# Folding each chunk's states in one step of sixteen matmuls, with other TensorE work placed around the folds in a new order

## The chip, the cores and the metric

The kernel runs on all 8 cores of one Trainium2 chip. Each core takes half of one of the four sequences (256 tokens of 512) and works alone. The metric is the device time of the slowest core, in microseconds (us). Below, "the span" is the time from the first to the last instruction of the profiled core; the device time holds a little more around it.

## The reference

The first half is a selective state space layer, the second a mixture of experts of which every expert is computed and weighed. Cut to what is computed:

```python
x = x + tanh(g_xattn) * ssm(ctx_1024, z=layernorm(x), ...)
x = x + tanh(g_ffn) * moe(layernorm(x), ...)

# ssm, for 512 channels e, 16 states n, step t
u     = silu(conv4(in_proj_w @ ctx) + conv_b)
B, C  = x_proj_w[...] @ u                       # 16 rows each
delta = softplus(dt_proj_w @ (x_proj_w[:16] @ u) + dt_proj_b)
state = state * exp(delta * A) + (delta * u) * B      # 512 x 16, step by step
y     = (sum over n of state * C + D * u) * silu(z)

# moe, 2048 tokens of 512 values, 8 experts of width 128 and a shared one
probs  = softmax(x @ gate_w.T); two best experts, their shares renormalised
down   = x @ wd[e].T + bd[e];   h = gelu(down) * share[e]
out    = sum over e of h @ wu[e].T + shares @ bu + gelu(x @ ws_d.T + bs_d) @ ws_u.T + bs_u
```

## The kernel before

A core holds its 512 channels as four chunks of 128 partitions. The states of a chunk are laid out as four blocks of 32 channels, each block on 128 partitions (32 channels by 4 groups of states) and 1024 columns (4 states of 256 steps). So there are 16 blocks, numbered j, of which chunk c owns 4c to 4c+3. Each block is scanned by VectorE in two halves of 512 columns (L988; 32 halves, numbered h = 2j and 2j+1) and then multiplied by C: on GpSimd for whole blocks (L699), or on VectorE by halves (L994) for blocks 5, 8 and 15. ScalarE makes the decays ahead of each scan (L825).

What the change touches is the step behind it on TensorE, the fold: y of a chunk is the sum over the 16 states. `add_skip` (L1257) first writes D * u of the chunk into the y bank. Then `sum_blocks` adds the weighed blocks: one matmul for each block r and each state column s, with the 128 x 32 matrix `fold` of ones as weights, 256 columns of the block as the moving operand, and the 32 partitions of block r (`quadrants[r]`) of the y bank as the output. That is 4 x 4 = 16 matmuls per chunk, all on line L1263. Each matmul of float32 shows as two MATMUL records in the trace, each with its weight load.

Before the change the fold of chunks 0, 1 and 2 is made in two parts. Part 0 takes blocks 0 and 1 of the chunk, part 1 blocks 2 and 3; in a part the order is state by state and, within a state, one block after the other. Each part waits only for the weighed blocks that it reads. For chunk 3, `last_states` has four parts: blocks 12 and 13; half of block 15; block 14; the other half of block 15.

When the fold of chunk c is done (semaphore `folded`), VectorE makes the gate of the chunk: L1004 multiplies y by the gate, L1008 adds it to x2, which is the input of the experts' layer. A gate stands at a fixed place in VectorE's order: gate 0 after half 18, gate 1 after half 21, gate 2 after half 29 and gate 3 at the end. After gate 1 come the scan of half 22, `start_states` (L977, the start values of chunk 3's states, which GpSimd adds in with L692 before chunk 3 can be scanned), and the scan of half 23.

The other TensorE work in this stretch is:

- `arg` (L1209) and `sum_lead` (L1225): the contribution of the other half of the sequence to the start state. VectorE multiplies 32 units (L968, numbered 0 to 31). Each lead sum waits for two units; the last one, number 15, for unit 31. `sum_lead` also writes 32 partitions per matmul, and takes the four quadrants in turn. ScalarE then copies the sum out, and `pick` (L1238) moves it for `start_states`.
- `down` (L1343): the product of chunk c of x2 with the down weights of expert e, 128 x 128 weights and 256 columns, two matmul records each. It waits for gate c. Those of chunk 0 also wait for their PSUM bank: experts 4 and 5 for lead unit 29, experts 0 and 1 for unit 30, experts 6 and 7 for `start_states` of chunk 3.
- `token_sums` (L1320) waits for gate c (and for chunk 0, for the scan of half 23), `token_squares` (L1327) for ScalarE's squares of x2 (L837). They are small: two matmuls of few columns each.
- `turn` (L1299): transposes of x2; `spread` (L1310): spreads the norm over partitions.

The order of all this on TensorE is a list written out by hand, `order_on_pe`. Nothing reorders it: a step that waits holds all that stands behind it. After the last `token_squares` VectorE does the norm and the choice of experts (L1075 and on), while TensorE goes on with the last down products; then follow the up products (L1398, L1401), and VectorE adds them up (L1137).

Of the kernel before, what the change touches and what calls it, by code (L numbers as in the profile page):

```python
# [18 lines left out]
NW = DM // P  # L19
# [21 lines left out]
BLOCKS = P // BLOCK  # L41
OWN = NS // SUB
# [7 lines left out]
HALVES = 2  # L50
# [16 lines left out]
DU_ON_ACT = {2: 4, 3: 7}  # L67
SUMS_FIRST = True
DOWN_BEFORE_FOLD = 5
DOWN_BEFORE_STATES = 4  # L70
ROWS_FROM = 22
FIRST_MULTIPLIES = {(1, "keep"): (0, 2), (2, "delta"): (2, 3), (2, "suffix"): (3, 4), (2, "du"): (4, 5), (2, "keep"): (5, 6),
                    (3, "delta"): (6, 7), (3, "suffix"): (7, 8), (3, "du"): (8, 9), (3, "keep"): (9, START_AFTER)}
# [129 lines left out]
def order_on_pe():  # L203
    pairs = len(LEADS) // 2
    per_chunk = UNITS // 2
    yield "arg", 0
    yield "du", 0
    yield "arg", 1
    yield "arg", 2
    yield "du", 1  # L210
    yield "arg", 3
    yield "sum", 0
    for m in range(2, pairs):
        if m == DU_ON_PE[3]:
            yield "du", 3
        yield "arg", 2 * m
        if m == DU_ON_PE[2]:
            yield "du", 2
        if (m - 2) % per_chunk == per_chunk - 1:
            yield "pick", (m - 2) // per_chunk  # L220
        yield "arg", 2 * m + 1
        yield "sum", m - 1
        if m == FOLD_FIRST_AT:
            yield "skip", 0
            yield "fold", (0, 0)
            yield "fold", (0, 1)
    yield from (("down", (e, 0)) for e in (4, 5))
    yield "skip", 1
    yield "fold", (1, 0)
    yield "sum", pairs - 1  # L230
    yield "fold", (1, 1)
    yield "pick", NW - 1
    yield from (("down", (e, 0)) for e in (0, 1))
    yield from (("down", (e, 0)) for e in (2, 3))
    yield from (("down", (e, 0)) for e in (6, 7))
    yield "tokens", 0
    yield "squares", 0
    yield from (("down", (e, 1)) for e in range(0, DOWN_BEFORE_FOLD))
    yield "skip", 2
    yield "fold", (2, 0)  # L240
    yield "fold", (2, 1)
    yield from (("down", (e, 1)) for e in range(DOWN_BEFORE_FOLD, 8))
    yield "tokens", 1
    yield "squares", 1
    yield "skip", NW - 1
    yield "states", 0
    yield from (("down", (e, 2)) for e in range(0, DOWN_BEFORE_STATES))
    yield "tokens", 2
    yield "squares", 2
    yield "states", 1  # L250
    yield "states", 2
    yield "states", 3
    yield "turn", 0
    yield "turn", 1
    yield "turn", 2
    yield "tokens", 3
    yield from (("down", (e, 2)) for e in range(DOWN_BEFORE_STATES, 6))
    yield "squares", 3
    yield from (("down", (e, 2)) for e in range(6, 8))
    yield from (("down", (e, 3)) for e in range(0, 1))  # L260
    yield "spread", 0
    yield "turn", 3
    yield from (("down", (e, 3)) for e in range(1, 3))
    yield "spread", 1
    yield from (("down", (e, 3)) for e in range(3, 8))
    yield from (("down", (NX, c)) for c in range(0, NW))
# [47 lines left out]
def halves_weighed(h):  # L314

    return sum(i // HALVES in WEIGHED_ON_DVE for i in range(h))
# [7 lines left out]
def mamba_moe_kernel(nc, xz, xT, ctxT, per_partition, in_wT, dt_wT, dt_b, down_w, down_rows, up_w, up_b, out):  # L324
    bc_dram = nc.dram_tensor("bc_scratch", (2 * NS, HALF), F32, kind="Internal").ap()

    with ExitStack() as ctx:
# [813 lines left out]
        def _(pe):  # L1141
# [114 lines left out]
                pe.wait_ge(h0_ready, 3)  # L1256
                nc.tensor.matmul(ps[:, Y_BANK, 0:HALF], diag_d[:, c, :], u[:, c, HALF:L], start=True, stop=False)  # L1257

            def add_states(c, blocks, parts):

                for s in parts:
                    for r in blocks:
                        last = nc.tensor.matmul(ps[quadrants[r], Y_BANK, 0:HALF], fold[:],  # L1263
                                                block_states(BLOCKS * c + r)[:, s * HALF:(s + 1) * HALF],
                                                start=False, stop=s == OWN - 1)
                return last

            def sum_blocks(c, part):

                last = BLOCKS * c + 2 * (part + 1)  # L1270
                if halves_weighed(HALVES * last) > 0:
                    pe.wait_ge(weighed_dve, halves_weighed(HALVES * last))
                pe.wait_ge(weighed_pool, weighed_until(last, False))
                ins = add_states(c, range(2 * part, 2 * part + 2), range(OWN))
                if part == 1:
                    ins.then_inc(folded, 1)

            def last_states(part):

                c, last = NW - 1, BLOCKS - 1  # L1280
                if part == 0:
                    sum_blocks(c, 0)
                if part == 1:
                    pe.wait_ge(weighed_dve, halves_weighed(N_HALVES - 1))
                    add_states(c, (last,), range(S_HALF))
                if part == 2:
                    pe.wait_ge(weighed_pool, weighed_until(N_BLOCKS - 1, False))
                    add_states(c, (last - 1,), range(OWN))
                if part == 3:
                    pe.wait_ge(weighed_dve, halves_weighed(N_HALVES))  # L1290
                    add_states(c, (last,), range(S_HALF, OWN)).then_inc(folded, 1)

            def transpose_x2(c):
                if c == 0:
# [53 lines left out]
            for what, k in order_on_pe():  # L1348
# [6 lines left out]
                if what == "pick":  # L1355
                    pick_states(k)
                if what == "fold":
                    sum_blocks(*k)
                if what == "skip":
                    add_skip(k)  # L1360
                if what == "states":
                    last_states(k)
                if what == "down":
                    down(*k)
                if what == "tokens":
# [108 lines left out]
```

## Time and profile before

| | us |
|---|---|
| median of 3 runs | 141.37 |
| lowest and highest of the 3 | 141.12, 141.37 |
| the profiled execution, whole | 141.32 |
| its span, slowest core (core 5) | 139.6 |
| spans of the 8 cores | 139.0 to 139.6 |
| TensorE busy, share of the span | 124.4, 89% |
| VectorE busy | 112.7, 81% |
| GpSimd busy | 100.5, 72% |
| ScalarE busy | 84.3, 60% |
| fold matmuls (L1263), records in the trace | 128, in four chunks of 32 |

The shares of busy time are means over stages that differ. VectorE is nearly always busy up to about 92 us and has gaps after it; TensorE has gaps up to about 82 us and hardly any after. The device time of the profiled execution is 1.7 us more than its span, for what lies around the kernel's instructions.

### The profile page before, as it was taken

Reading aid. Unit: us, or ns where it says so; the run is one execution under the profiler, and the core shown is the slowest. Engines: PE = TensorE matmul, PEld = TensorE weight load, DVE = VectorE, ACT = ScalarE, POOL = GpSimd, SP = SyncE. Lnnn points to the kernel's source line nnn. Section 1 sums busy time; section 2 is a strip of 40 time slices with the busy share of each in tenths; the row PEclk is TensorE's granted clock in tenths of the full one; section 3 lists DMA queues with packets and bytes.
Section 4 is the critical chain, followed back from the end, with each engine's and each line's share of the span. In section 5 each row is a group of like instructions: output and inputs, shape, how many; then the busy total and the mean of one; then the engine's idle time right before and its main releaser. Section 6 shows DMA issues by size and latency. Waiting matters only on the chain.

```text
span 139.6 us, 2220 instructions; the slowest of 8 cores (139.0 to 139.6 us)
## 1 busy us (share of the span) xinstructions
PE 124.4 (89%) x724; PEld 67.3 (48%) x724; DVE 112.7 (81%) x190; ACT 84.3 (60%) x177; POOL 100.5 (72%) x81
## 2 busy tenths in 40 slices
PE   6989968879989887985599999999999999999990
PEld 6635504424435223521245445785767788444430
DVE  6009992899999999999999999769990289989872
ACT  3119459988594879999773596469991145431000
POOL 5699977619995999799999999999980027630000
PEclk9999999999999999999999999999999999999999
DMA  3999700489997043898540595000000000000101
GB/s 126 175 291 296 285 3 9 150 129 205 338 274 208 25 89 73 221 272 321 154 80 0 160 343 180 1 0 0 0 5 0 0 2 0 5 0 0 75 0 75
DMA packets 5775, 15.94 MB, mean 114 GB/s; under 512 B 586, under 2 KB 1386, under 8 KB 5124
## 3 DMA queue, kind: packets, MB, share of 16 engines
q1 hardware_dynamic: 5764, 15.80, 40.5%
q8 instruction: 6, 0.10, 0.3%
q14 instruction: 5, 0.04, 0.1%
HBM read 11.05 MB, written 0.56 MB: 83 GB/s over the span
## 4 chain that ended last, share of the span: by engine, by line
PE 45%; DVE 32%; issue 10%; DMA 4%; ACT 4%; SPq 1%; DVEq 1%
PE ps L1343 12%; PE ps L1398 11%; PE ps L1263 8%; DVE lead L968 7%; DVE states L988 7%; DVE u L913 6%; DMA states<-in_ctxT 4%; PE ps L1209 4%; DVE ps L988 3%; DVE z L938 2%; PE ps L1225 2%; DVE states L994 2%; PE ps L1327 1%; PE ps L1401 1%; PE ps L1320 1%
## 5 line engine op out<-in xcount | busy, mean ns | idle before, releaser
L1209 PE MATMUL ps<-diag_a,suffix 128*128 128x512 f32 x64 | 33.6, 625 | 2.8 <-DVE lead L968 1.9
L675 POOL TENSOR_TENSOR states<-dd_own,b_own 128x1024 f32<-128x1024 f32 x12 | 28.1, 2366 | 4.3 <-DMA dd_own<-dd 4.3
L825 ACT ACTIVATE ps<-dd_own,per_p 128x255 f32<-128x255 f32 x64 | 27.9, 468 | 4.1 <-DVE states L988 2.8
L804 ACT ACTIVATE ps<-ps 128x512 f32<-128x512 f32 x32 | 18.6, 585 | 11.8 <-PE ps L1209 11.8
L988 DVE TENSOR_TENSOR_SCAN states<-ps,states 128x512 f32<-128x512 f32 x20 | 24.2, 1208 | 0.0
L699 POOL TENSOR_TENSOR states<-states,c_own 128x1024 f32<-128x1024 f32 x10 | 23.5, 2363 | 0.0
L968 DVE TENSOR_TENSOR lead<-ps,du_t 128x512 f32<-128x512 f32 x32 | 21.4, 671 | 0.3 <-ACT ps L804 0.2
L1343 PE MATMUL ps<-x,w_down 128*128 128x256 f32 x72 | 17.6, 388 | 0.3 <-issue 0.3
L1209 PEld LDWEIGHTS ps<-diag_a,suffix 128*128 128x128 f32 x64 | 10.1, 189 | 12.5 <-issue 11.4
L1398 PE MATMUL ps<-w_up,diag_a 128*128 128x512 f32 x36 | 15.9, 592 | 0.0
L655 POOL TENSOR_TENSOR diag_a<-ident,per_p 128x2048 f32<-128x2048 f32 x4 | 14.3, 3613 | 0.8 <-ACT per_p L727 0.8
L1343 PEld LDWEIGHTS ps<-x,w_down 128*128 128x128 f32 x72 | 13.0, 190 | 2.8 <-issue 1.3
L1225 PEld LDWEIGHTS ps<-lead,b_t 128*32 128x32 f32 x256 | 6.0, 108 | 16.2 <-DVE lead L968 13.2
L1225 PE MATMUL ps<-lead,b_t 128*32 128x128 f32 x256 | 10.3, 278 | 3.9 <-DVE lead L968 3.8
L1137 DVE SCALAR_TENSOR_TENSOR z<-ps,gated_share,z 128x512 f32<-128x512 f32 x16 | 12.0, 749 | 1.5
L913 DVE SCALAR_TENSOR_TENSOR u<-ps,per_p,u 128x511 f32<-128x511 f32 (+2 forms) x12 | 8.2, 744 | 5.6 <-ACT u L731 5.5
L1263 PE MATMUL ps<-states,fold 128*32 128x256 f32 x96 | 10.5, 381 | 0.1
L1398 PEld LDWEIGHTS ps<-w_up,diag_a 128*128 128x128 f32 x36 | 6.8, 190 | 7.7 <-issue 5.7
L675 POOL TENSOR_TENSOR diag_a<-dd_own,b_own 128x1024 f32<-128x1024 f32 x4 | 9.4, 2356 | 0.0
L719 POOL TENSOR_TENSOR diag_a<-diag_a,dd 128x256 f32<-128x256 f32 x9 | 6.3, 733 | 3.9 <-ACT dd L881 2.3
L988 DVE TENSOR_TENSOR_SCAN diag_a<-ps,diag_a 128x512 f32<-128x512 f32 x6 | 7.2, 1219 | 1.7 <-POOL diag_a L692 1.1
L1155 PE MATMUL ps<-states 128*128 128x512 f32 x16 | 8.1, 650 | 0.4 <-DMA states<-in_ctxT 0.4
(141 smaller groups left out, 182.4 us busy)
## 6 DMA issues: line engine op xcount, KB each, us to landing
dd_own<-dd SPq DMA_DIRECT2D x16, 256.0 KB, 5.2
w_down<-in_down_w SPq DMA_DIRECT2D x2, 1152.0 KB, 10.2
states<-in_down_rows SPq DMA_DIRECT2D x1, 2048.0 KB, 8.8
w_up<-in_up_w SPq DMA_DIRECT2D x1, 1280.0 KB
z<-in_xz SPq DMA_DIRECT2D x1, 1024.0 KB, 10.3
w_up<-in_up_w SPq DMA_DIRECT2D x1, 1024.0 KB
states<-in_in_wT SPq DMA_DIRECT2D x2, 256.0 KB, 3.7
states<-in_ctxT SPq DMA_DIRECT2D x2, 256.0 KB, 4.5
```

Of the source, the lines that this page charges most:

```text
L675: nc.gpsimd.tensor_tensor(block_states(j).rearrange("p (s l) -> p s l", l=HALF), dd_own[:, j % DD_RING, 1, None, :].broadcast_to([P, OWN, ...
L699: nc.gpsimd.tensor_tensor(block_states(j), block_states(j), c_own[:], ALU.mult).then_inc(weighed_pool, 1)
L804: nc.scalar.activation(bank, bank, ACT.Exp).then_inc(lead_exp, 1)
L825: nc.scalar.activation(decay_bank(h)[:, k * HALF + 1:(k + 1) * HALF], dd_own[:, j % DD_RING, 0, 1:HALF], ACT.Exp, scale=a_own[:, j, s:s + ...
L913: ins = nc.vector.scalar_tensor_tensor(u[:, c, d:], ps[:, IN_BANKS[c], 0:L - d], conv_taps[:, c, TAPS - 1 - d:TAPS - d], u[:, c, d:], ALU. ...
L968: nc.vector.tensor_tensor(lead[:, i % LEAD_RING].rearrange("p (n e) -> p n e", e=P), ps[:, LEAD_BANKS[i % len(LEAD_BANKS)], :].rearrange(" ...
L988: nc.vector.tensor_tensor_scan(to, decay_bank(h), half_states(h), 0.0, ALU.mult, ALU.add).then_inc(scanned, 1)
L1209: nc.tensor.matmul(ps[:, bank, :], suffix[:, c, t * P:(t + 1) * P], diag_a[:, c, g * GROUP:(g + 1) * GROUP, :].rearrange("p n e -> p (n e) ...
L1225: last = nc.tensor.matmul(ps[n * BLOCK:(n + 1) * BLOCK, LEAD_SUM_BANK, g * P:(g + 1) * P], b_t[:, t, g * GROUP + n:g * GROUP + n + 1].broa ...
L1263: last = nc.tensor.matmul(ps[quadrants[r], Y_BANK, 0:HALF], fold[:], block_states(BLOCKS * c + r)[:, s * HALF:(s + 1) * HALF], start=False ...
L1343: last = nc.tensor.matmul(ps[:, DOWN_BANKS[e], at:at + HALF], w_down[:, c, e, :], x2[:, c, :], start=c == 0 and (e == NX or e % 2 == 0), s ...
L1398: last = nc.tensor.matmul(o, h[:, e, tile], w_up[:, e, :], start=True, stop=e < NX)
```

## The change

Only the order on TensorE and the shape of the fold change; the orders on VectorE, ScalarE, GpSimd and the DMA queue are the same before and after, with the same waits. `sum_blocks` now folds a whole chunk in one step. For each state it goes over all four blocks, so that four matmuls that write four different quadrants of the y bank follow each other; before, in a part, it was two. The number of matmuls is the same, sixteen per chunk. The one step waits for all four weighed blocks of the chunk before its first matmul. Chunk 3 has no parts any more.

```diff
-DOWN_BEFORE_STATES = 4
+DOWN_BEFORE_STATES = 6
...
         if m == FOLD_FIRST_AT:
             yield "skip", 0
-            yield "fold", (0, 0)
-            yield "fold", (0, 1)
-    yield from (("down", (e, 0)) for e in (4, 5))
+            yield "fold", 0
+    yield from (("down", (e, 0)) for e in (4, 5, 0, 1))
+    yield "sum", pairs - 1
     yield "skip", 1
-    yield "fold", (1, 0)
-    yield "sum", pairs - 1
-    yield "fold", (1, 1)
+    yield "fold", 1
     yield "pick", NW - 1
-    yield from (("down", (e, 0)) for e in (0, 1))
...
     yield "skip", NW - 1
-    yield "states", 0
     yield from (("down", (e, 2)) for e in range(0, DOWN_BEFORE_STATES))
     yield "tokens", 2
     yield "squares", 2
-    yield "states", 1
-    yield "states", 2
-    yield "states", 3
+    yield "fold", NW - 1
...
-            def sum_blocks(c, part):
-
-                last = BLOCKS * c + 2 * (part + 1)
+            def sum_blocks(c):
+
+                last = BLOCKS * (c + 1)
                 if halves_weighed(HALVES * last) > 0:
                     pe.wait_ge(weighed_dve, halves_weighed(HALVES * last))
                 pe.wait_ge(weighed_pool, weighed_until(last, False))
-                ins = add_states(c, range(2 * part, 2 * part + 2), range(OWN))
-                if part == 1:
-                    ins.then_inc(folded, 1)
+                for s in range(OWN):
+                    for r in range(BLOCKS):
+                        last = nc.tensor.matmul(ps[quadrants[r], Y_BANK, 0:HALF], fold[:],
+                                                block_states(BLOCKS * c + r)[:, s * HALF:(s + 1) * HALF],
+                                                start=False, stop=s == OWN - 1)
+                last.then_inc(folded, 1)
```

The first place is TensorE's order around the last lead sum, before. L1343 is `down`, L1257 `add_skip`, L1263 the fold, L1225 `sum_lead`, L1238 `pick`; a count stands behind the x, of matmuls, not records.

```order
L1225 MATMUL ps<-lead,b_t 32x128 x8
L1343 MATMUL ps<-x,w_down 128x256 x2
L1257 MATMUL ps<-u,diag_d 128x256
L1263 MATMUL ps<-states,fold 32x256 x8
L1225 MATMUL ps<-lead,b_t 32x128 x8
L1263 MATMUL ps<-states,fold 32x256 x8
L1238 MATMUL ps<-pick,lead_sum 128x4 x4
L1343 MATMUL ps<-x,w_down 128x256 x6
```

The same place after, where the lines have other numbers: L1315 is `down`, L1250 `add_skip`, L1260 the fold, L1218 `sum_lead`, L1231 `pick`.

```order
L1218 MATMUL ps<-lead,b_t 32x128 x8
L1315 MATMUL ps<-x,w_down 128x256 x4
L1218 MATMUL ps<-lead,b_t 32x128 x8
L1250 MATMUL ps<-u,diag_d 128x256
L1260 MATMUL ps<-states,fold 32x256 x16
L1231 MATMUL ps<-pick,lead_sum 128x4 x4
L1315 MATMUL ps<-x,w_down 128x256 x4
```

Two down products moved ahead of the last lead sum, and the skip and the whole fold of chunk 1 moved behind it.

The second place is TensorE's order from the skip of chunk 3 to the last squares, before. L1320 is `token_sums`, L1327 `token_squares`, L1299 `turn`.

```order
L1257 MATMUL ps<-u,diag_d 128x256
L1263 MATMUL ps<-diag_a,fold 32x256 x8
L1343 MATMUL ps<-x,w_down 128x256 x4
L1320 MATMUL ps<-token_w,x 128x9 x2
L1327 MATMUL ps<-consts,dd 128x1 x2
L1263 MATMUL ps<-diag_a,fold 32x256 x8
L1299 MATMUL ps<-ident,x 128x128 x6
L1320 MATMUL ps<-token_w,x 128x9 x2
L1343 MATMUL ps<-x,w_down 128x256 x2
L1327 MATMUL ps<-consts,dd 128x1 x2
L1343 MATMUL ps<-x,w_down 128x256 x3
```

And after, where L1292 is `token_sums`, L1299 `token_squares` and L1271 `turn`.

```order
L1250 MATMUL ps<-u,diag_d 128x256
L1315 MATMUL ps<-x,w_down 128x256 x6
L1292 MATMUL ps<-token_w,x 128x9 x2
L1299 MATMUL ps<-consts,dd 128x1 x2
L1260 MATMUL ps<-diag_a,fold 32x256 x16
L1271 MATMUL ps<-ident,x 128x128 x6
L1292 MATMUL ps<-token_w,x 128x9 x2
L1299 MATMUL ps<-consts,dd 128x1 x2
L1315 MATMUL ps<-x,w_down 128x256 x3
```

Two down products that stood between the last token sums and the last squares moved ahead of the fold of chunk 3, and its first part moved behind the other down products.

## Rows read from the trace of the kernel before

**Rows 1.** The windows view: busy us and record counts, then PEclk, DMA share, GB/s.
```profile
core 5: us, PE busy (x) PEld busy (x) DVE busy (x) ACT busy (x) POOL busy (x), PEclk, DMA share, GB/s
62.00:64.00 2.00, 1.09 (x2) 0.26 (x2) 1.81 (x4) 2.00 (x5) 2.00 (x2) 1.00 1.00 273
110.00:136.00 26.00, 26.00 (x86) 15.18 (x85) 21.71 (x50) 6.95 (x15) 7.13 (x10) 1.00 0.03 11
```

**Rows 2.** VectorE's waits after 60 us: who, for whom, us in total, times, longest.
```profile
DVE ps L1004 <- PE ps L1263: 5.0, 2, 3.7
```

**Rows 3.** The page's groups: fold and lead sum; mean ns of one behind busy us.
```profile
L1225 PE MATMUL ps<-lead,b_t 128*32 128x128 f32 x256 | 10.3, 278 | 3.9 <-DVE lead L968 3.8
...
L1263 PE MATMUL ps<-states,fold 128*32 128x256 f32 x96 | 10.5, 381 | 0.1
```

**Rows 4.** Timeline of TensorE, 82 to 90 us: start, us, what, records, idle ahead.
```profile
82.36 1.10 PE L1343 MATMUL ps<-x,w_down 128*128 128x256 f32 x4 [0.26 <-issue]
...
85.74 0.64 PE L1225 MATMUL ps<-lead,b_t 128*32 128x128 f32 x16
86.22 1.90 PE L1263 MATMUL ps<-states,fold 128*32 128x256 f32 x16
88.04 1.05 PE L1238 MATMUL ps<-pick,lead_sum 128*128 128x4 f32 x8
88.96 2.84 PE L1343 MATMUL ps<-x,w_down 128*128 128x256 f32 x12
```

**Rows 5.** Timeline of TensorE around the fold of chunk 2.
```profile
92.16 0.61 PE L1327 MATMUL ps<-consts,dd 128*128 128x1 f32 x4
...
94.87 0.59 PE L1257 MATMUL ps<-u,diag_d 128*128 128x256 f32 x2
95.39 3.89 PE L1263 MATMUL ps<-states,fold 128*32 128x256 f32 x32
99.21 1.56 PE L1343 MATMUL ps<-x,w_down 128*128 128x256 f32 x6
...
101.42 0.68 PE L1257 MATMUL ps<-u,diag_d 128*128 128x256 f32 x2
```

**Rows 6.** Timeline of TensorE around the last parts of chunk 3's fold.
```profile
103.88 1.99 PE L1343 MATMUL ps<-x,w_down 128*128 128x256 f32 x8
105.71 0.51 PE L1320 MATMUL ps<-token_w,x 128*128 128x9 f32 x4
...
106.59 1.96 PE L1263 MATMUL ps<-diag_a,fold 128*32 128x256 f32 x16
...
111.00 0.50 PE L1327 MATMUL ps<-consts,dd 128*128 128x1 f32 x4
```

**Rows 7.** Timeline of VectorE, 83 to 109 us.
```profile
83.31 0.67 DVE L968 TENSOR_TENSOR lead<-ps,du_t 128x512 f32<-128x512 f32 x1
...
85.02 0.67 DVE L968 TENSOR_TENSOR lead<-ps,du_t 128x512 f32<-128x512 f32 x1
...
88.16 0.49 DVE L1004 SCALAR_TENSOR_TENSOR ps<-ps,per_p,z_gate 128x256 f32<-128x256 f32 x1 [1.34 <-PE ps L1263]
...
90.29 1.22 DVE L988 TENSOR_TENSOR_SCAN states<-ps,states 128x512 f32<-128x512 f32 x1
92.61 3.52 DVE L988 TENSOR_TENSOR_SCAN diag_a<-ps,diag_a 128x512 f32<-128x512 f32 x3 [1.11 <-POOL diag_a L692]
...
100.77 0.42 DVE L1008 TENSOR_TENSOR x<-x,ps 128x256 f32<-128x256 f32 x1
...
104.23 0.69 DVE L994 TENSOR_TENSOR diag_a<-ps,c_own 128x512 f32<-128x512 f32 x1
108.59 0.49 DVE L1004 SCALAR_TENSOR_TENSOR ps<-ps,per_p,z_gate 128x256 f32<-128x256 f32 x1 [3.67 <-PE ps L1263]
```

**Rows 8.** Timeline of ScalarE: the squares of chunks 0 and 3.
```profile
91.70 0.40 ACT L837 ACTIVATE dd<-x 128x256 f32<-128x256 f32 x1
...
109.57 0.42 ACT L837 ACTIVATE dd<-x 128x256 f32<-128x256 f32 x1 [4.54 <-DVE x L1008]
```

**Rows 9.** Timeline of GpSimd: blocks 10 and 11 are weighed.
```profile
92.52 4.69 POOL L699 TENSOR_TENSOR states<-states,c_own 128x1024 f32<-128x1024 f32 x2
```

More of the change, by code:

```diff
@@ L239, in order_on_pe @@
     yield "skip", 2
-    yield "fold", (2, 0)
-    yield "fold", (2, 1)
+    yield "fold", 2
     yield from (("down", (e, 1)) for e in range(DOWN_BEFORE_FOLD, 8))
@@ L1257, in add_skip @@
                 nc.tensor.matmul(ps[:, Y_BANK, 0:HALF], diag_d[:, c, :], u[:, c, HALF:L], start=True, stop=False)
-            def add_states(c, blocks, parts):
-                for s in parts:
-                    for r in blocks:
+            def sum_blocks(c):
+                last = BLOCKS * (c + 1)
+                if halves_weighed(HALVES * last) > 0:
+                    pe.wait_ge(weighed_dve, halves_weighed(HALVES * last))
+                pe.wait_ge(weighed_pool, weighed_until(last, False))
+                for s in range(OWN):
+                    for r in range(BLOCKS):
                         last = nc.tensor.matmul(ps[quadrants[r], Y_BANK, 0:HALF], fold[:],
@@ L1265, in add_states @@
                                                 start=False, stop=s == OWN - 1)
-                return last
-            def sum_blocks(c, part):
-                last = BLOCKS * c + 2 * (part + 1)
-                if halves_weighed(HALVES * last) > 0:
-                    pe.wait_ge(weighed_dve, halves_weighed(HALVES * last))
-                pe.wait_ge(weighed_pool, weighed_until(last, False))
-                ins = add_states(c, range(2 * part, 2 * part + 2), range(OWN))
-                if part == 1:
-                    ins.then_inc(folded, 1)
[L1278 to L1291, printed above, removed]
+                last.then_inc(folded, 1)
             def transpose_x2(c):
@@ L1357, in _ @@
                 if what == "fold":
-                    sum_blocks(*k)
+                    sum_blocks(k)
                 if what == "skip":
                     add_skip(k)
-                if what == "states":
-                    last_states(k)
                 if what == "down":
```

## The prediction

> **What bounds the kernel now.** I read the busy time by stretch first, then who waits for whom, then the timelines of the engines around the folds. From 110 to 136 us TensorE is busy for all 26.00 us, and the other engines are not [rows 1]. So whatever releases the last squares (L1327) earlier on TensorE brings the end forward by the same amount, as long as what stands behind them keeps its order, and it does. Before that, VectorE's last work for the scan ends at 104.23 + 0.69 = 104.92 [rows 7], yet it starts gate 3 only at 108.59, after 3.67 us of waiting for the fold. All its waits for a fold after 60 us come to 5.0 us in two pieces, 3.7 and 1.3: gates 3 and 1 [rows 2, 7]. Gates 0 and 2 never wait, so a faster fold 0 or an earlier fold 2 is worth nothing to them. The kernel ends late because TensorE reaches and finishes the last fold late.
>
> **What one fold costs.** In a part, two quadrants take turns. The 16 records of a part take 1.90 us from the first start to the last end, one lasts 0.38 [rows 3, 4]: (1.90 - 0.38) / 7 = 0.217 us from one pair to the next. A down product with full 128 x 128 weights and as many columns takes (2.84 - 0.38) / 11 = 0.224 us per record [rows 4], its own length taken as the same 0.38. So a pair of fold records costs what one full record costs: two quadrants run side by side. Do four? The lead sum goes over four quadrants with 128 columns: 16 records, 0.64 us, one 0.28 [rows 3, 4], so (0.64 - 0.28) / 3 = 0.12 us per four. Half of the full record's 0.224 is 0.112. Four cost about what one does there. I therefore take a fold of 32 records as eight groups of 0.219: last group starts after 1.53 us, the end comes 0.38 later, the next step can start after 8 x 0.219 + 0.09 = 1.84, with 0.09 for leaving (the parts show 88.04 - 86.22 = 1.82 for eight pairs). Both ends for this price: 0.12 x 2 = 0.24 us per group at best measured overlap, which is 0.2 us more per fold, and 0.434 us if four quadrants run only as two pairs, 1.72 us more per fold. Nothing shows less than 0.213 to 0.217 per group, so there is hardly a lower end.
>
> The Trainium skill ("TensorE: Matmul & The Clock Gate", Measured speedup vs the span model) gives 3.07x for four packed row tiles, and puts column tiles near it. By that a group would take 0.22 x 4 / 3.07 = 0.29 us, an estimate; this trace's lead sum, at 0.12 us per four of half the columns, comes out lower. It is weighed as a rival below.
>
> **Chunk 1.** Down 4 and 5 start at 82.36 as before. Down 0 and 1 wait for lead unit 30, which ends at 83.31 + 0.67 = 83.98 [rows 7]; they run from 84.03 to 84.9. The last lead sum waits for unit 31, 85.02 + 0.67 = 85.69, and starts at 85.74, exactly as before [rows 4, 7]. So before, the first fold part filled the time that now holds two downs and 1.6 us of idling: this idle time eats most of fold 1's gain. From there: the sum to the next step 0.48 [rows 4] plus 0.09 for the change of shape, skip at 86.31; skip to fold 0.52 [rows 5], fold at 86.83; its end at 86.83 + 1.53 + 0.38 = 88.74, gate 1 at 88.80 instead of 88.16: 0.64 later. Pick stands at 88.67, two of the following downs are already made.
>
> Behind gate 1 on VectorE stand the scan of half 22, the start values and the scan of half 23, all 0.64 later; the last ends at 90.29 + 1.22 + 0.64 = 92.15. Chunk 3's scans began at 92.61 after 1.11 us of waiting for GpSimd's L692 [rows 7], which itself ran behind its own queue, so the 0.64 disappears in that gap. On TensorE, token sums 0 need half 23: 92.20. Squares 0 need ScalarE's, which follow the scan of half 22: 91.70 + 0.40 + 0.64 = 92.74 [rows 8], squares at 92.79 instead of 92.16. At this point the change has lost 0.63 us.
>
> **Chunk 2.** Squares to fold took 95.39 - 92.16 = 3.23 [rows 5], so TensorE arrives at 96.02. But the one step needs all four blocks, and block 11 is weighed at 92.52 + 4.69 = 97.21 [rows 9]. Before, the first part ran under this wait. Now TensorE idles 1.24 us and starts at 97.26; behind it stand the downs, tokens and squares of chunk 1, which nobody misses meanwhile. Next step at 97.26 + 1.84 = 99.10, before 99.21 [rows 5]: 0.11 ahead. The faster fold has paid back the late arrival and the lost overlap, and little more.
>
> **Chunk 3, where the gain is.** Skip 3: 99.10 + (101.42 - 99.21) = 101.31; gate 2 is done at 100.77 + 0.42 = 101.19 [rows 7], so it is not held. Skip 0.44. Four downs took 105.71 - 103.88 = 1.83 [rows 6], six take 1.83 + 4 x 0.217 = 2.70: tokens 2 at 104.45. Tokens and squares 106.59 - 105.71 = 0.88: fold 3 at 105.33. VectorE's last half is there at 104.92, so the fold is not held, with 0.4 us to spare. End: 105.33 + 1.53 + 0.38 = 107.24; gate 3 at 107.28 instead of 108.59: 1.31 earlier. Checked against the pieces from skip 3 on: before, the fold's parts took 1.85 and 1.98 and the skip 0.61; now the fold takes 1.91 to its end and the skip 0.44, and two more downs add 0.87. That is 1.92 + 0.17 - 0.87 = 1.22, and with the 0.11 it is 1.33, the same but for rounding.
>
> After gate 3, ScalarE's squares end at 109.57 + 0.42 - 1.31 = 108.68 [rows 8]. Before, two downs stood between the last tokens and the last squares, and these ran at 111.00 though their input was there at 109.99 [rows 6, 8]. Now nothing stands between: 108.73. That is 2.27 earlier. What follows has the same order and the same work, on TensorE and on all the engines that it feeds, so the end moves by 2.27.
>
> **Sum.** 1.31 from the last fold and 0.96 from the two downs moved ahead of it, of which 0.87 was paid inside the 1.31. Profiled execution: 141.32 - 2.27 = 139.05. The median of the runs is 0.05 above it: 139.1.
>
> Cost nothing: fold 0, 1.7 us shorter, since gate 0 does not wait and VectorE's order holds the pace there; the load of the down rows, which waits for the first fold and now starts earlier. The change also makes TensorE change between 32-column and 128-column weights more often around the last lead sum: four times instead of two. The trace prices one at about 0.09 us (95.39 - 94.87 = 0.52 for two records of 0.217), which is in the sum; chunk 3 changes twice less. The Trainium skill ("TensorEngine Tiling (Array Packing)", Key Properties) says that a change of tiling mode drains the engine. Were a drain a whole record's 0.38 us instead, the two added ones would cost 0.6 us more, and the wait for block 11 would swallow it: the same sum.
>
> **Rivals.**
> A. Four quadrants run only as two pairs. Then each fold takes 3.5 us as before, but all of its work stands behind the last wait. Gate 1 comes at 90.5, 2.4 later; start values, L692 and with them GpSimd's weighing slip 0.7, VectorE's scans about 1.5; fold 2 starts at 97.9 and ends its stay at 101.5, fold 3 starts at 107.6, gate 3 at 111.4, 2.9 late; less the 0.96: 1.9 slower, 143.2. It decides from the point where a group of four costs more than about 0.36 us: two folds lie on the path, 16 groups, and 2.27 / 16 = 0.14 more for each uses the gain up. Against it speak the lead sum's records; for it, that no row shows four quadrants with 256 columns. 6%.
> B. Four overlap in part: a group costs a third more than a pair does, 0.217 x 4 / 3 = 0.29 us. Folds 2 and 3 each cost 8 x 0.07 = 0.56 more on the path: 139.05 + 1.12 = 140.2. The lead sum's 0.12 per 128 columns speaks against it; that it has half the columns leaves room. 9%. It is the case that the skill's 3.07x above would make.
> C. TensorE's clock falls in the new gaps. It now idles 0.8 and 0.85 us near 84 us and 1.24 us near 96. Against it: in the window from 62 to 64 us TensorE is idle for 0.91 of 2.00 us, and the granted clock stays at 1.00 [rows 1]. If it fell to 1.2 GHz after 96 us, fold 2 and the downs after it, 3.2 us, would take twice as long: 142.3. Nothing at the lower level is in the rows, so that is rough. 3%. The Trainium skill ("TensorE: Matmul & The Clock Gate", What you observe) says that the activity of the engine is what releases the throttle; by that rule too a thinner stretch is a risk, and rows 1 show that this one was borne.
> D. The late gate 1 passes on to the last scan: VectorE's last half 0.64 later, 105.56, fold 3 held 0.3 us: 139.35. This lies in the forecast's own range. A second form: the last squares come earlier, but VectorE's norm and routing behind them are the bound, so that only the 1.31 of gate 3 arrive: 140.0. Against it, TensorE alone is without a gap there [rows 1]. 4%.
> That the change doesn't do what it says can't be, since the order shows it.
>
> **Chances.** The forecast with its small variants (139.05, from 138.7 to 139.5) 78%, A 6, B 9, C 3, D's second form 4. Within 0.2% (0.28 us) of before, about what a measurement of this kernel can tell from no change, lie only mixtures of B with C or D: 3%, taken from these. Slower are A and C: 9%. Faster 88%. The range takes in the forecast's own and B: 138.5 to 140.3.
>
> **What would show it.** The fold's 32 records take 1.9 us from first start to last end, starts of groups 0.22 apart. TensorE idles twice near 84 us for lead units, then up to 97.26 for GpSimd. Gate 1 starts near 88.8, gate 3 near 107.3, the last squares near 108.7. Gate 3's wait shrinks from 3.67 to about 2.3 us. The prediction is wrong if the fold's records are further apart, if the last VectorE half ends later than 105.3, or if TensorE shows gaps after the last squares.

## The result, and the profile after

The changed kernel takes 139.36 us (median of 4 runs, 139.23 to 139.65) against 141.37 before. The ratio is 0.9864, with a 95% interval of 0.9845 to 0.9883. The forecast was 139.1 us, faster, with a range of 138.5 to 140.3. In some executions below the granted clock of some cores was lower (down to 0.81 instead of 1.00) and the time longer; unless the text says otherwise, times and ratios are those of the other executions.

| | before | after |
|---|---|---|
| median, us | 141.37 | 139.36 |
| the profiled execution, whole | 141.32 | 139.23 |
| its span, slowest core | 139.6 | 137.5 (core 6) |
| TensorE busy | 124.4, 89% | 118.4, 86% |
| gate 3 on VectorE starts | 108.59 | 107.55 |

Gate 0, which no fold holds, starts at 81.45 on the profiled core of after and at 81.32 on that of before. The same 0.13 us lies between the two already ahead of fold 0 (its skip starts at 73.69 and 73.56), so times of after are compared below with 0.13 taken off.

This is VectorE's timeline of the changed kernel (start, duration, line, operands; in brackets the idle time ahead and who ended it). L997 is the gate, L987 the last weighing.

```profile
81.45 0.48 DVE L997 SCALAR_TENSOR_TENSOR ps<-ps,per_p,z_gate 128x256 f32<-128x256 f32 x1
...
89.08 0.49 DVE L997 SCALAR_TENSOR_TENSOR ps<-ps,per_p,z_gate 128x256 f32<-128x256 f32 x1 [2.13 <-PE ps L1260]
...
92.74 3.52 DVE L981 TENSOR_TENSOR_SCAN diag_a<-ps,diag_a 128x512 f32<-128x512 f32 x3 [0.33 <-POOL diag_a L685]
...
104.37 0.69 DVE L987 TENSOR_TENSOR diag_a<-ps,c_own 128x512 f32<-128x512 f32 x1
107.55 0.49 DVE L997 SCALAR_TENSOR_TENSOR ps<-ps,per_p,z_gate 128x256 f32<-128x256 f32 x1 [2.49 <-PE ps L1260]
```

Gate 1 waits longer than before (2.13 against 1.34 us), gate 3 shorter (2.49 against 3.67) [rows 7]. The late gate 1 costs VectorE's scans nothing: the scans of chunk 3 start at 92.74, 0.13 later than before, and the gap ahead of them has shrunk from 1.11 to 0.33 us. It took up the delay.

TensorE's timeline of the changed kernel, around folds 1, 2 and 3 (L1260), shows where the time went. L1250 is the skip, L1218 the lead sum, L1315 the down products, L1292 and L1299 tokens and squares, L1368 the up product.

```profile
84.25 1.10 PE L1315 MATMUL ps<-x,w_down 128*128 128x256 f32 x4 [0.66 <-DVE lead L961]
85.88 0.64 PE L1218 MATMUL ps<-lead,b_t 128*32 128x128 f32 x16 [0.52 <-DVE lead L961]
86.45 0.70 PE L1250 MATMUL ps<-u,diag_d 128*128 128x256 f32 x2
87.08 1.93 PE L1260 MATMUL ps<-states,fold 128*32 128x256 f32 x32
...
97.49 1.93 PE L1260 MATMUL ps<-states,fold 128*32 128x256 f32 x32 [1.11 <-POOL states L692]
...
101.56 0.68 PE L1250 MATMUL ps<-u,diag_d 128*128 128x256 f32 x2
102.07 2.75 PE L1315 MATMUL ps<-x,w_down 128*128 128x256 f32 x12
104.66 0.51 PE L1292 MATMUL ps<-token_w,x 128*128 128x9 f32 x4
...
105.54 1.93 PE L1260 MATMUL ps<-diag_a,fold 128*32 128x256 f32 x32
...
109.02 0.59 PE L1299 MATMUL ps<-consts,dd 128*128 128x1 f32 x4
...
116.68 7.03 PE L1368 MATMUL ps<-w_up,diag_a 128*128 128x512 f32 x16
```

GpSimd's timeline of the changed kernel has the end of block 11 (92.62 + 4.71 = 97.33):

```profile
92.62 4.71 POOL L692 TENSOR_TENSOR states<-states,c_own 128x1024 f32<-128x1024 f32 x2
```

TensorE's timeline of the kernel before has the second part of fold 2, taken from 97.33 us on, and the first up product:

```profile
97.36 1.92 PE L1263 MATMUL ps<-states,fold 128*32 128x256 f32 x16
...
118.58 7.03 PE L1398 MATMUL ps<-w_up,diag_a 128*128 128x512 f32 x16
```

A fold's 32 records take 1.93 us, where the parts of fold 2 took 3.89 together [rows 5]. TensorE idles 1.11 us ahead of fold 2, for GpSimd's block 11, and reaches skip 3 at 101.56 - 0.13 = 101.43, the same as before (101.42, [rows 5]). Up to there nothing is won, and the reason is block 11: the second part of fold 2 started at 97.36 before, and the whole fold starts at 97.49 - 0.13 = 97.36 now. Behind that wait eight pairs took 1.85 us to the next step (99.21 - 97.36, [rows 5]), and eight groups of four take 1.86 (99.35 - 97.49). What stood ahead of the wait before is now made side by side with the rest, for nothing.

From skip 3 to the last squares TensorE needs 7.46 us instead of 9.58 (111.00 - 101.42, [rows 5, 6]): 2.12 us. From the last squares to the first up product it needs 7.66 instead of 7.58 (116.68 - 109.02 and 118.58 - 111.00). So the up products start 2.03 us earlier; the medians differ by 2.01 and the profiled executions by 2.09.

### The profile page after: what moved, and what is told of

Read it like the earlier page. It is cut to its first block, busy times and chain, and to the rows that moved or that the text cites. A ratio compares the mean times of both kernels' runs of the same rounds, so it can differ in the third digit from the quotient of the medians.

```text
span 137.5 us, 2218 instructions; the slowest of 8 cores (136.4 to 137.5 us)
## 1 busy us (share of the span) xinstructions
PE 118.4 (86%) x724; PEld 64.0 (47%) x724; DVE 112.7 (82%) x190; ACT 84.4 (61%) x177; POOL 100.4 (73%) x81
## 4 chain that ended last, share of the span: by engine, by line
PE 33%; POOL 27%; DVE 20%; issue 8%; DMA 4%; ACT 4%; SPq 1%; DVEq 0%; POOLq 0%
POOL states L692 12%; PE ps L1368 11%; PE ps L1315 7%; POOL diag_a L668 7%; DVE u L906 6%; POOL states L668 6%; DMA states<-in_ctxT 4%; PE ps L1202 4%; DVE states L981 4%; DVE lead L961 3%; PE ps L1260 3%; DVE z L931 2%; POOL z_gate L645 2%; PE ps L1371 1%; PE ps L1218 1%
## 5 line engine op out<-in xcount | busy, mean ns | idle before, releaser
L1202 PE MATMUL ps<-diag_a,suffix 128*128 128x512 f32 x64 | 33.9, 626 | 3.0 <-DVE lead L961 2.1
L797 ACT ACTIVATE ps<-ps 128x512 f32<-128x512 f32 x32 | 18.7, 585 | 10.9 <-PE ps L1202 10.9
L961 DVE TENSOR_TENSOR lead<-ps,du_t 128x512 f32<-128x512 f32 x32 | 21.5, 673 | 0.3 <-ACT ps L797 0.2
L1315 PE MATMUL ps<-x,w_down 128*128 128x256 f32 x72 | 17.8, 387 | 1.4 <-DVE lead L961 0.7
L1202 PEld LDWEIGHTS ps<-diag_a,suffix 128*128 128x128 f32 x64 | 10.0, 189 | 12.9 <-issue 11.9
L1368 PE MATMUL ps<-w_up,diag_a 128*128 128x512 f32 x36 | 15.9, 592 | 0.0
L1315 PEld LDWEIGHTS ps<-x,w_down 128*128 128x128 f32 x72 | 13.0, 190 | 4.2 <-issue 2.8
L1218 PE MATMUL ps<-lead,b_t 128*32 128x128 f32 x256 | 10.3, 278 | 4.8 <-DVE lead L961 4.8
L1218 PEld LDWEIGHTS ps<-lead,b_t 128*32 128x32 f32 x256 | 6.0, 108 | 17.1 <-DVE lead L961 14.1
L1368 PEld LDWEIGHTS ps<-w_up,diag_a 128*128 128x128 f32 x36 | 6.8, 190 | 7.7 <-issue 5.7
L1148 PE MATMUL ps<-states 128*128 128x512 f32 x16 | 7.5, 615 | 1.0 <-DMA states<-in_ctxT 1.0
L692 POOL TENSOR_TENSOR diag_a<-diag_a,c_own 128x1024 f32<-128x1024 f32 x3 | 7.1, 2417 | 0.0
```

The lines of the kernel that those rows point to most:

```text
L692: nc.gpsimd.tensor_tensor(block_states(j), block_states(j), c_own[:], ALU.mult).then_inc(weighed_pool, 1)
L797: nc.scalar.activation(bank, bank, ACT.Exp).then_inc(lead_exp, 1)
L961: nc.vector.tensor_tensor(lead[:, i % LEAD_RING].rearrange("p (n e) -> p n e", e=P), ps[:, LEAD_BANKS[i % len(LEAD_BANKS)], :].rearrange(" ...
L1202: nc.tensor.matmul(ps[:, bank, :], suffix[:, c, t * P:(t + 1) * P], diag_a[:, c, g * GROUP:(g + 1) * GROUP, :].rearrange("p n e -> p (n e) ...
L1218: last = nc.tensor.matmul(ps[n * BLOCK:(n + 1) * BLOCK, LEAD_SUM_BANK, g * P:(g + 1) * P], b_t[:, t, g * GROUP + n:g * GROUP + n + 1].broa ...
L1315: last = nc.tensor.matmul(ps[:, DOWN_BANKS[e], at:at + HALF], w_down[:, c, e, :], x2[:, c, :], start=c == 0 and (e == NX or e % 2 == 0), s ...
```

## The experiments

**Is the whole gain behind skip 3?** The kernel before, with the change made for chunk 3 alone:

```diff
-DOWN_BEFORE_STATES = 4
+DOWN_BEFORE_STATES = 6
...
     yield "skip", NW - 1
-    yield "states", 0
     yield from (("down", (e, 2)) for e in range(0, DOWN_BEFORE_STATES))
     yield "tokens", 2
     yield "squares", 2
-    yield "states", 1
-    yield "states", 2
-    yield "states", 3
+    yield "states", 0
...
+                add_states(c, range(BLOCKS), range(OWN)).then_inc(folded, 1)
```

The last line is the one step that takes the place of `last_states`' four parts: all four blocks, state by state.

> The kernel before with the change made for chunk 3 alone: its fold is one step of sixteen matmuls over four quadrants, behind six down products, tokens and squares; chunks 0 to 2 keep their parts and their places. Theory of the prediction (the whole gain arises behind skip 3): TensorE reaches skip 3 at 101.42, at most 0.1 us later than in the changed kernel, so 139.4 us, within 0.2 of the changed kernel. Rival (the shorter folds 0 to 2 bring part of the gain): 140.0 us or more.

Measured: 139.35 us (139.16 to 139.39), ratio 0.9855, interval 0.9841 to 0.9870. That is the changed kernel's own time, 139.36. The folds 0 to 2 in one step, the moved lead sum and the moved downs of chunk 0 together are worth nothing that these intervals (0.2 to 0.3 us to either side) can tell.

**What are the two moved downs worth?** The same kernel with four downs ahead of the fold instead of six:

> As the run with chunk 3 alone, but with four down products ahead of the fold and two between the last tokens and the last squares, as before. Theory of the prediction: TensorE arrives at 104.6, VectorE's last half is there at 104.92 and holds the fold for 0.4 us; gate 3 comes 1.6 us earlier than before, the last squares too: 139.7 to 139.8 us, so the two moved downs are worth 0.3 to 0.6 us of the gain. If the moved downs carried the 0.96 us that the prediction puts down to them, this would be 140.3 us.

Measured: 139.79 us (139.63 to 139.93, three executions), ratio 0.9889, interval 0.9872 to 0.9905; 0.4 to 0.5 us more than with six. Its TensorE timeline (L1260 is the fold, L1332 the downs, L1309 and L1316 tokens and squares):

```profile
102.20 1.89 PE L1332 MATMUL ps<-x,w_down 128*128 128x256 f32 x8
...
105.26 1.93 PE L1260 MATMUL ps<-diag_a,fold 128*32 128x256 f32 x32 [0.38 <-DVE diag_a L991]
...
108.27 0.61 PE L1309 MATMUL ps<-token_w,x 128*128 128x9 f32 x4 [0.27 <-DVE x L1005]
108.73 1.11 PE L1332 MATMUL ps<-x,w_down 128*128 128x256 f32 x4
109.68 0.50 PE L1316 MATMUL ps<-consts,dd 128*128 128x1 f32 x4
```

The fold stands so much earlier now, with no first part ahead of it, that TensorE arrives 0.38 us before VectorE's last half is weighed. Two more downs ahead of it fill that wait. So of the 2.0 us the one-step fold of chunk 3 gives some 1.55, and the two downs the rest.

The move by itself, in the kernel before with its parts kept (`DOWN_BEFORE_STATES = 4` to `6`, nothing else):

> The kernel before with one number changed: six down products instead of four ahead of the last parts of chunk 3's fold, so none between the last tokens and the last squares. Theory (TensorE's work after skip 3 is the bound, and a move within it only helps where an idle gap or a wait is filled): the fold ends 0.87 us later, the last squares 0.94 earlier relative to it: 141.3 us, within 0.2 us of before. If the moved downs were worth the 0.96 us that the prediction gives them: 140.4 us.

Measured: ratio 1.001, interval 0.998 to 1.004, the same time as before within what can be told. The last squares do come right behind the last tokens, but the fold ends as much later: counted from gate 0, gate 3 starts 0.86 us later than before and the last squares 0.08 earlier. A move within a stretch that TensorE's work fills leaves its length as it is.

**Do four quadrants run side by side because they stand next to each other?** The changed kernel with other orders of the same sixteen matmuls, still in one step. The loops of pairs are shown; the comments, which are not in the kernels, tell the others:

```diff
-                for s in range(OWN):
-                    for r in range(BLOCKS):
+                # pairs:  all states of blocks 0, 1, then all of blocks 2, 3
+                for s, r in [(s, r) for part in range(2) for s in range(OWN) for r in (2 * part, 2 * part + 1)]:
+                # blocks: for r in range(BLOCKS): for s in range(OWN)
+                # twos:   two states of each block, then the other two
+                # threes: three states of each block, then the fourth of each
```

> The changed kernel with one edit: the sixteen matmuls of a fold go over blocks 0 and 1 for all four states and then over blocks 2 and 3 for all four, still in one step behind one wait. Theory S (only matmuls that stand next to each other in the program run side by side): 16 pairs of 0.217 us, each fold 1.73 us longer than the 1.87 us of the changed kernel; fold 2 and fold 3 lie on the path, so 139.36 + 3.4 = 142.8 us, about the price of rival A. Theory L (TensorE looks some records ahead and starts one of a free quadrant): fold 0 of the kernel before, made of two such halves without a wait between them, took 2.75 us from its start to the next step, 0.9 more than 1.87; two on the path make 139.36 + 1.8 = 141.1 us.

> The changed kernel with one edit: the fold goes block by block, all four states of block 0, then of block 1 and so on. Theory S: no two neighbours write different quadrants but at three seams, so about 30 steps of 0.217 us instead of 8, over 4.5 us more per fold, two on the path: above 148 us. Theory L with a reach of about 8 records (in fold 0 of the kernel before, the second half started when 6 records of the first were left): blocks 0 and 1 side by side at once, block 2 from about the fourth step, block 3 from about the sixth, so about 14 steps instead of 8, 1.4 us more per fold: 139.36 + 2.8 = about 142.2 us.

Pairs: 141.1 us, ratio 0.9977, interval 0.9966 to 0.9987; theory L's 141.1. This also splits the gain: one step with only two quadrants in turn is worth about 0.3 us against before, and taking all four in turn about 1.7 more. Blocks: 147.78 and 148.03 us, ratio 1.0463, interval 1.0442 to 1.0484, near theory S's 148 and far from L's 142; whether for S's reason the traces must decide. Fold 0 in each, first pairs, then blocks:

```profile
74.26 2.82 PE L1260 MATMUL ps<-states,fold 128*32 128x256 f32 x32
```

```profile
74.29 4.59 PE L1260 MATMUL ps<-states,fold 128*32 128x256 f32 x32
```

If only neighbours ran side by side, pairs would take about 3.6 us and blocks about 6.4 (29 steps of 0.216, the last 0.38). If the reach were eight records, as I had read from the pairs, blocks would take about 3.4. Neither holds. So S is wrong, and its 148 us for blocks was right by luck. The starts of single records suggest the rule (the trace does not name the quadrant of a record; which is which follows from the order in the program and from 0.216 us between two of one quadrant): block by block, the first record of block 1 starts at 75.18, together with the fifth of block 0, when three of block 0 are still to start; in pairs, the second half starts with the fifth pair, when three of each quadrant are still to start. So I took as theory Q: each quadrant holds one running record and three that wait, and TensorE hands records out strictly in order until it meets a quadrant that is full. A small model of that (0.216 us per record and quadrant, 0.38 for the last, and 0.007 from one record handed out to the next, as the starts within a group of the changed kernel are apart) gives 1.93, 2.79 and 4.51 us for the three orders. Two orders that it had not seen tested it.

> The changed kernel with the fold in another order: two states of block 0, two of block 1, two of block 2, two of block 3, then the other two of each; each quadrant gets four records in a row. Theory Q (each quadrant has room for one running record and three that wait, and TensorE hands records out in order until it meets a full quadrant): the model gives 1.93 us for the changed kernel's fold, 2.79 for the pairs (2.82 measured), 4.51 block by block (4.59 measured), and 1.97 us for this one, so 139.4 us. Rival W (one window over all records, of the size that the pairs show): the first record of block 1 would start late, as block by block it did after four records of block 0, and the fold would take 2.4 us or more: 140.4 us or more.

> The changed kernel with three states of each block in a row, then the fourth of each: six records in a row for each quadrant. Theory Q (one running, three waiting per quadrant, handed out in order): every quadrant after the first starts about two steps later than the one before, and the fold takes 3.2 us from first start to last end. Rival (a window over all records that is as wide as the pairs show, with six records overtaken): about 2.8 us.

Twos took 139.55 us, ratio 0.9847, interval 0.9829 to 0.9866. From the same stretch of its trace:

```profile
74.35 1.97 PE L1260 MATMUL ps<-states,fold 128*32 128x256 f32 x32
```

Threes:

```profile
74.17 3.30 PE L1260 MATMUL ps<-states,fold 128*32 128x256 f32 x32
```

| order of a fold | records in a row per quadrant | model, us | measured, us | whole kernel, us |
|---|---|---|---|---|
| changed kernel | 2 | 1.93 | 1.93 | 139.36 |
| twos | 4 | 1.97 | 1.97 | 139.55 |
| pairs | 2, in two halves | 2.79 | 2.82 | 141.1 |
| threes | 6 | 3.21 | 3.30 | 142.48 (one run) |
| blocks | 8 | 4.51 | 4.59 | 147.78, 148.03 |

Theory Q fits five orders within 0.09 us, two of them put on record first. A sixth stands in the kernel before: its last parts of chunk 3 write one quadrant with two matmuls, another with four, and the first again with two, and took 1.96 us [rows 6]; the model gives 1.93. Four records of one quadrant in a row (two float32 matmuls) cost 0.04 us per fold, six cost 1.37. The rival with one window over all records, which put twos at 2.4 us or more and threes at 2.8, falls.

The 148 us of the block order are more than folds 2 and 3 explain (2.66 us each more), and here folds 0 and 1 count too. Fold 0 is followed on TensorE by the arguments (L1202, `arg`) of the next lead units; ScalarE takes their exponential (L797), and VectorE multiplies the unit (L961). With a fold of 4.59 us they come too late, and VectorE waits 1.50 us for ScalarE where it doesn't wait in the changed kernel. VectorE's timeline of the block order:

```profile
80.59 0.69 DVE L961 TENSOR_TENSOR lead<-ps,du_t 128x512 f32<-128x512 f32 x1 [1.50 <-ACT ps L797]
...
83.16 0.48 DVE L997 SCALAR_TENSOR_TENSOR ps<-ps,per_p,z_gate 128x256 f32<-128x256 f32 x1
```

Gate 0 starts 1.7 us later than the changed kernel's (81.45). The long fold 1 then holds gate 1, and the gap ahead of chunk 3's scans is too small for both. GpSimd's timeline of that kernel:

```profile
95.76 0.23 POOL L685 TENSOR_TENSOR diag_a<-diag_a,h 128x16 f32<-128x16 f32 x1 [3.28 <-DVE h L970]
```

In the changed kernel this stood at 92.44 without a wait. So folds 0 and 1 together cost 3.3 us through the scans, about half each, and folds 2 and 3 2.66 each: 139.36 + 8.6 = 148.0. A shorter fold 0 gained nothing; a longer one is free only as far as this wait allows: the 2.82 us of pairs hold nobody, while 3.30, in threes, make VectorE wait 0.21 us at the same place.

**What is the idle time ahead of fold 2 worth?** The changed kernel with `DOWN_BEFORE_FOLD = 8` instead of 5, so that three downs of chunk 1 fill the 1.11 us:

> The kernel with three downs of chunk 1 moved ahead of fold 2, a second time. In the first session four of its cores ran at a granted clock of 0.81 from 106 us on, in every execution, and the others had a span of 137.4 us. If that fall comes from the kernel's own order (denser work on TensorE before it), it shows again, 145 us. If it was that session's chip, this is 139.2 us.

Measured: 139.08 us, ratio 0.9855, interval 0.9836 to 0.9874. In its first session, whose expectation was as follows, all six executions took 144.7 to 145.5 us, at a mean granted clock of 0.95 on two to four cores. Five later executions of the same kernel ran at 1.00, so the order alone doesn't bring it about; but of the 23 executions of the three other kernels tried in that session only one had a lower clock, so the session alone doesn't either. The cause stays open.

> The changed kernel with the last three down products of chunk 1 moved ahead of fold 2, into the 1.11 us in which TensorE waits for GpSimd's block 11. Theory G (gate 2, which VectorE makes after half 29 and ends at 101.33, holds skip 3): TensorE reaches skip 3 only 0.2 us earlier whatever is filled in, 139.2 to 139.4 us. Rival P (TensorE's work alone is the bound from 97 us on): the filled gap comes back whole, 138.3 us.

The gap is filled, and another opens at skip 3, which needs gate 2:

```profile
99.32 0.61 PE L1292 MATMUL ps<-token_w,x 128*128 128x9 f32 x4
...
101.25 0.70 PE L1250 MATMUL ps<-u,diag_d 128*128 128x256 f32 x2 [0.61 <-DVE x L1001]
```

Theory G holds: 1.1 us of idle time filled, 0.2 to 0.3 us returned, which is hardly more than the intervals can tell from nothing. Only work that would otherwise stand behind skip 3 is worth bringing forward.

**A version that beats both.** Such work exists: the shared expert's down products, which stood at the very end, for chunks whose input is there.

```diff
-DOWN_BEFORE_STATES = 6
+DOWN_BEFORE_STATES = 4
...
     yield from (("down", (e, 1)) for e in range(0, DOWN_BEFORE_FOLD))
+    yield from (("down", (NX, c)) for c in range(2))
     yield "skip", 2
     yield "fold", 2
...
     yield from (("down", (e, 2)) for e in range(0, DOWN_BEFORE_STATES))
+    yield "down", (NX, 2)
     yield "tokens", 2
...
     yield "tokens", 3
-    yield from (("down", (e, 2)) for e in range(DOWN_BEFORE_STATES, 6))
+    yield "down", (NX, 3)
     yield "squares", 3
-    yield from (("down", (e, 2)) for e in range(6, 8))
-    yield from (("down", (e, 3)) for e in range(0, 1))
+    yield from (("down", (e, 3)) for e in range(0, 3))
     yield "spread", 0
     yield "turn", 3
-    yield from (("down", (e, 3)) for e in range(1, 3))
+    yield "down", (3, 3)
+    yield "down", (4, 2)
     yield "spread", 1
-    yield from (("down", (e, 3)) for e in range(3, 8))
-    yield from (("down", (NX, c)) for c in range(0, NW))
+    yield from (("down", (e, 2)) for e in range(5, 8))
+    yield from (("down", (e, 3)) for e in range(4, 8))
```

NX is the shared expert. Its sums share a PSUM bank with the token sums, so they now open no accumulation group of their own there, their wait for the norm is gone, and VectorE's step that takes the down sums (L1104 in the kernel before) counts them first.

> The changed kernel with work that nothing waits for put in its gaps: the shared expert's down products of chunks 0 and 1 stand ahead of fold 2, in the 1.11 us of waiting for block 11; that of chunk 2 ahead of fold 3, that of chunk 3 ahead of the last squares; two experts' downs of chunk 2 move behind the last squares, where the downs of chunk 3 come first. Theory (TensorE's work is the bound behind skip 3, and this takes two products, 0.87 us, out of it and 0.1 us of waiting): 138.4 us. Rival (the chain of squares, norm, scaling on GpSimd and gelu has no more than 0.2 us to spare under the up products): 139.1 us or more.

> The kernel with the shared expert's products in the gaps, a second time. Its trace had the up products begin 0.9 us earlier than in the changed kernel, measured from gate 0. Theory (this gap-filling is worth 0.6 to 0.9 us): 138.5 to 138.8 us, clearly below the changed kernel in the same session. Rival (the first session's difference was one between sessions): 139.3 us.

Measured: 139.05 us beside 141.7 for the kernel before in that session (ratio 0.982, interval 0.979 to 0.985), which is its rival's 139.1 and not its theory's 138.4, and 138.6 in the second, ratio 0.9816, interval 0.9801 to 0.9832. Of the changed kernel itself the second session leaves two executions, 139.22 and 139.38:

> The changed kernel itself, timed beside the two that follow, so that differences of 0.3 us can be read: 139.3 us, ratio 0.986 to the kernel before.

So the rearranged kernel is about 0.7 us below the changed one, with the changed kernel's side resting on two runs there and on its interval of the first result, 0.9845 to 0.9883, which lies wholly above. The trace of the rearranged kernel, at fold 2 and at the first up product (L1367):

```profile
93.66 3.27 PE L1314 MATMUL ps<-x,w_down 128*128 128x256 f32 x14
...
97.58 1.93 PE L1261 MATMUL ps<-states,fold 128*32 128x256 f32 x32 [0.22 <-POOL states L693]
...
115.90 4.53 PE L1367 MATMUL ps<-w_up,diag_a 128*128 128x512 f32 x10
```

This kernel fills the gap and reorders what stands behind skip 3 as well; the runs do not part the two. The gap ahead of fold 2 is down from 1.11 to 0.22 us. Counted from gate 0 (81.57 there, 81.45 in the changed kernel), the up products start 34.33 us later instead of 35.23 (116.68 in the changed kernel).

## Why the prediction was right, and where a step missed

The direction, the size and the place were right. One wait, the split of the gain and one rival's premise were not, and some terms were off by amounts that partly cancel.

- **Four quadrants side by side.** Forecast 1.53 + 0.38 = 1.91 us per fold, measured 1.93. The ends of 0.24 and 0.434 us per group were not needed. The estimate by the Trainium skill ("TensorE: Matmul & The Clock Gate", Measured speedup vs the span model), 0.29 us per group, is not borne out: a group of four is 0.216 us here, as a pair is.
- **Chunk 1.** Gate 1 was put at 88.80 and came at 89.08 - 0.13 = 88.95. Of these 0.15 us, 0.11 are the entry from the skip into the fold, which takes 0.63 us after a lead sum (87.08 - 86.45), not the 0.52 taken from [rows 5]. The idle pieces of 0.66 and 0.52 us stand where they were put; I had said 0.8 and 0.85, counting from the last start and not from the last end. The lateness of gate 1 vanished in the gap ahead of chunk 3's scans, as forecast. By the order shown, the changes between 32 and 128 columns around the last lead sum are five instead of three, not four instead of two; the two added ones, which were priced, are the same.
- **Chunk 2.** Fold 2 was put at 97.26, came at 97.36. Skip 3: forecast 101.31, came at 101.43. The 0.11 us that the faster fold should have won by then did not appear. The term that was mis-sized is TensorE's release by GpSimd: 0.05 us was put behind the end of block 11, and the trace shows 0.16 (97.49 - 97.33). The kernel before had paid the same: the second part of its fold 2 started at 97.36, behind the same block. That wait stood in the trace of before, inside the 3.89 us of [rows 5], and was not read.
- **Chunk 3.** Fold 3 forecast at 105.33, came at 105.41; gate 3 at 107.28, came at 107.42; the last squares at 108.73, came at 108.89. Of the 0.16 us at the last squares, 0.12 were there at skip 3. From skip 3 to fold 3 it took 3.98 us where 4.02 was forecast: the skip 0.51 instead of 0.44, but the six downs 2.59 instead of 2.70. From fold 3 to gate 3 it took 2.01 instead of 1.95, and from gate 3 to the squares 1.47 instead of 1.45. Behind the last squares another 0.08 were lost, where the prediction took the stretch up to the up products as equally long (it is 7.66 against 7.58). So the sum of 2.27 came out as 2.03 at the up products and 2.01 in the medians.
- **How the 2.27 was split.** The prediction said 1.31 from the fold and 0.96 from the two downs moved ahead, of which 0.87 was paid inside the 1.31. Alone the move is worth nothing (ratio 1.001), and beside the short fold it is worth 0.4 to 0.5 us, because it fills a wait of 0.38. The account was right as a sum, and misleading as a list of causes: what pays is the short last fold, and the two downs keep it from waiting.
- **Rival A** stood on a wrong premise. It priced pairs at 3.5 us per fold and the kernel at 143.2; pairs in one step take 2.82 and the kernel 141.1. It also said that no row shows four quadrants with 256 columns. The trace of before does, in fold 0, whose two parts found their blocks ready and ran into each other. This is TensorE's timeline of the kernel before:

```profile
74.19 2.82 PE L1263 MATMUL ps<-states,fold 128*32 128x256 f32 x32
76.94 1.12 PE L1209 MATMUL ps<-diag_a,suffix 128*128 128x512 f32 x2
```

  Fold 0 took 2.82 us there, fold 2, whose second part had to wait, 3.89 [rows 5], with the same instructions. The 32 records of fold 0 in 2.82 us are more than two quadrants at a time can make (16 pairs of 0.217 take 3.6), so that row would have shown the overlap before the change.
- **Rival C**, the clock in the new gaps: in the traces of the changed kernel the granted clock stays at 1.00 (2.4 GHz) over both gaps. The windows view of the second trace of the changed kernel (columns as in [rows 1], the clock is the third number from the end):

```profile
84.00:86.00 2.00, 1.10 (x4) 0.68 (x4) 2.00 (x4) 1.22 (x4) 2.00 (x2) 1.00 0.71 280
96.00:98.00 2.00, 0.94 (x11) 0.51 (x13) 1.64 (x2) 2.00 (x7) 2.00 (x2) 1.00 0.00 0
```

- **Rival D**: the last half of VectorE ends at 104.37 + 0.69 - 0.13 = 104.93, as before; its first form did not happen, nor did the second: the up products follow the last squares 7.66 us later, against 7.58 before.

## What to carry to other kernels

Read where an engine becomes the bound before pricing a saving: here four folds each needed 0.9 to 2 us less of TensorE's time and only the last one moved the end, since waits for VectorE's lead units (behind folds 0 and 1) and for GpSimd's block 11 (fold 2) took the rest. When matmuls write less than the full width, spread them over the quadrants so that no quadrant gets more than two float32 matmuls in a row, and put them behind one wait where the wait ends no later for it: when a wait falls between two pieces, they don't overlap (3.89 us against 2.82 for the same 32 records). A gap is worth filling only with work that would otherwise lie behind the next wait: three downs that were due before gate 2 anyway gave 0.2 to 0.3 us; two from the end of the list, together with a new order behind skip 3, gave about 0.7.

## What the runs showed of the hardware

- Records that write different 32-partition quadrants overlap even when they don't stand next to each other. A model with room for three waiting records in each quadrant beside the running one, and records handed out in order, tells how far. Five orders of the same sixteen matmuls took 1.93, 1.97, 2.82, 3.30 and 4.59 us, and the model gives 1.93, 1.97, 2.79, 3.21 and 4.51. That it is a queue per quadrant is inferred from these times; nothing in the trace names it.
- Four quadrants with 256 columns take 0.216 us per group, as long as one quadrant alone does in the block order: the overlap is complete.
- A step of TensorE that waits for GpSimd started 0.16 us behind the end of GpSimd's instruction as the profile gives it (97.49 against 97.33); one that waits for VectorE, in the run with four downs, 0.06 behind (105.26 against 105.20). The profile's ends on GpSimd are rough, so this is a rule for pricing from such rows, not a time of the chip.
